# GpSimd takes the three partition sums and the LayerNorm roots of a GNN attention kernel, and the order of the last output group is changed

**Profile.** The page is one execution under the profiler, slowest core; times in us unless marked ns, Lnnn a source line. Parts: engine busy times, 40 slices in busy tenths (PEclk is TensorE's granted clock), DMA queues, the critical chain, the costliest instruction groups (busy, mean ns, idle before and its releaser), DMA issues.

```text
span 237.1 us, 2583 instructions; the slowest of 8 cores (233.7 to 237.1 us)
## 1 busy us (share of the span) xinstructions
PE 228.4 (96%) x1012; PEld 189.7 (80%) x1012; DVE 191.3 (81%) x223; ACT 123.3 (52%) x143; POOL 0.2 (0%) x4
## 2 busy tenths in 40 slices
PE   7799999999999999999999999999999999999990
PEld 7588888888888888888888888888888888888880
DVE  0775886979179999988898999987999999752584
ACT  2656686853145775663332955554555565343132
POOL 0000000000000000000000000000000000000000
PEclk9999999999999999999999999999999999999998
DMA  6999955000999885582401842404040000000022
GB/s 135 304 349 294 336 189 177 0 3 4 319 304 323 310 324 192 176 273 86 175 0 4 295 147 88 174 2 180 3 176 0 0 3 0 0 1 0 3 85 92
DMA packets 10286, 32.75 MB, mean 138 GB/s; under 512 B 801, under 2 KB 929, under 8 KB 8226
## 3 DMA queue, kind: packets, MB, share of 16 engines
q1 hardware_dynamic: 10130, 32.32, 40.4%
q10 hardware_dynamic: 144, 0.26, 0.3%
HBM read 31.53 MB, written 1.05 MB: 137 GB/s over the span
## 4 chain that ended last, share of the span: by engine, by line
PE 94%; DMA 3%; DVE 2%; ACT 0%; issue 0%
PE bank L258 29%; PE bank L260 29%; PE bank L259 29%; DMA xw_s<-xw_in 3%; PE bank L276 2%; PE bank L280 1%; PE bank L284 1%; DVE y L717 1%; DVE stats L723 0%; PE bank L382 0%; ACT xt_h L427 0%; DVE y L790 0%; PE bank L344 0%; PE bank L338 0%; DVE nt L743 0%
## 5 line engine op out<-in xcount | busy, mean ns | idle before, releaser
L260 PE MATMUL bank<-p_h,lo 128*128 128x512 f32 x128 | 49.9, 390 | 0.0
L258 PE MATMUL bank<-p_h,hi 128*128 128x512 f32 x128 | 49.9, 389 | 0.0
L258 PE MATMUL bank<-qp_h,hi 128*128 128x512 f32 x128 | 49.8, 389 | 0.0
L260 PE MATMUL bank<-qp_h,lo 128*128 128x512 f32 x128 | 49.8, 389 | 0.0
L259 PE MATMUL bank<-p_l,hi 128*128 128x512 f32 x128 | 49.8, 389 | 0.0
L259 PE MATMUL bank<-qp_l,hi 128*128 128x512 f32 x128 | 49.8, 389 | 0.0
L527 DVE TENSOR_TENSOR lo<-raw,hi 128x1024 fp32r<-128x1024 f32 x34 | 41.2, 1217 | 0.1
L409 ACT ACTIVATE hi<-raw 128x1024 fp32r<-128x1024 f32 x34 | 35.2, 1045 | 5.2 <-DMA raw<-keyT_in 5.2
L463 ACT ACTIVATE mag<-t_s 128x1024 f32<-128x1024 f32 (+1 forms) x17 | 17.2, 1012 | 34.1 <-DVE t_s L585 34.1
L479 ACT ACTIVATE p_h<-t_s 128x1024 fp32r<-128x1024 f32 (+1 forms) x17 | 17.2, 1010 | 32.8 <-PE bank L260 32.8
L585 DVE TENSOR_TENSOR t_s<-bank,adj_s 128x1024 f32<-128x1024 f32 (+1 forms) x17 | 19.7, 1158 | 10.8 <-DMA adj_s<-adj_in 6.6
(11 more groups left out here) (107 smaller groups left out, 241.0 us busy)
## 6 DMA issues: line engine op xcount, KB each, us to landing
raw<-keyT_in SPq DMA_DIRECT2D x8, 1024.0 KB, 11.4
adj_s<-adj_in SPq DMA_DIRECT2D x8, 1024.0 KB, 8.7
raw<-value_in SPq DMA_DIRECT2D x8, 1024.0 KB, 5.4
xw_s<-xw_in SPq DMA_DIRECT2D x3, 512.0 KB, 8.1
wk_s<-Wk_in SPq DMA_DIRECT2D x4, 256.0 KB, 9.7
raw<-WmT_in SPq DMA_DIRECT2D x1, 1024.0 KB, 18.1
raw<-Wv_in SPq DMA_DIRECT2D x1, 1024.0 KB, 7.3
y<-x_in SPq DMA_DIRECT2D x1, 1024.0 KB, 6.5
```

The source lines that it names most:

```text
L258: pe.matmul(dst, ah, bh, start=start, stop=False, skip_group_check=True)
L260: return pe.matmul(dst, al, bh, start=False, stop=stop, skip_group_check=True)
```

**Timings so far.**

- median of 3 runs: 237.48 us (237.27 to 237.75)
- the profiled execution's own time: 238.88 us
- its span on the slowest core: 237.1 us (the cores: 233.7 to 237.1)
- TensorE matmuls busy: 228.4 us, 96%
- VectorE busy: 191.3 us, 81%
- ScalarE busy: 123.3 us, 52%
- GpSimd busy: 0.2 us, 4 instructions
- chain of waits: TensorE 94%, DMA 3%, VectorE 2%

**Task.**

```
q = x @ Wq.T + bq;  k = key @ Wk.T + bk;  v = value @ Wv.T + bv        # x, key, value: (4096, 512), weights (512, 512)
scores = (q @ k.T) / sqrt(4096)
s = scores * adj                                                       # adj: (4096, 4096)
s = where(abs(s) < 1e-05, -1e9, s)
out = softmax(s, axis=-1) @ v @ Wm.T + bm
return layernorm(x + out, eps=1e-05)                                   # over the 512 columns
```

**Patch.**

- GpSimd adds over the partitions, with `partition_all_reduce` on 128x512 float32, three times: the bias row of the scores (instead of two matmuls and a ScalarE copy out of PSUM), the value-bias row (instead of two matmuls), and the softmax row sums (instead of eight matmuls of one column). After the last, VectorE multiplies the replicated sums by the identity and reduces them, to have each row's own sum in its partition, and takes the reciprocal; these three operations stand in VectorE's order ahead of the low parts of o.
- GpSimd takes the inverse root of the variance with one `pow` per group and computes the shift of the first three groups. ScalarE's roots and VectorE's Newton steps go. Epsilon enters the statistics as a third tuple.
- VectorE rounds all four pieces of Wq to their high parts (before: one of four).
- ScalarE rounds the q columns between the pieces of Wk, and VectorE takes their low parts in the same order.
- The output groups are made in the order 0, 1, 2, 3 first half, 3 second half. The last scaling and the last store are done in two halves; the second half is stored from ScalarE's queue.

```diff
@@ -56,23 +57,23 @@
 P_RING = 4
 MAGS = 2
 WARM_UP = 10
-R_AT = (2, 2)
 TURN_AT, SPREAD_AT = (2, 1), (2, 3)
 TURN_BANK, TOP_BANK = 0, 1
 WVM_BANKS = (4, 5, 6, 7)
 O_BANKS = (0, 2, 3, 4)
-BIAS_BANK, SUM_BANK = 5, 6
+
 WHOLE, HALVES = slice(0, D), (slice(0, D // 2), slice(D // 2, D))
-OUT_PARTS = [(0, WHOLE, 7), (1, WHOLE, 1), (3, HALVES[0], 6), (2, WHOLE, 5), (3, HALVES[1], 0)]
-STAT_SLOTS = (0, 1, 3, 2, 4)
+OUT_PARTS = [(0, WHOLE, 7), (1, WHOLE, 1), (2, WHOLE, 6), (3, HALVES[0], 5), (3, HALVES[1], 0)]
+STATS, EPS_TUPLE = 6, 3
+STAT_WIDTH = 2 * STATS + EPS_TUPLE
+EPS_AT = (STATS, STATS, STATS, 2 * STATS)
 WVM_SPLITS = {3: 1, 12: 2, 13: 3}
-BM_UNIT, ROW_HI_UNIT, ROW_LO_UNIT, X_UNIT = 3, 4, 5, 8
-ROW_SPREAD_TILE = 11
+BM_UNIT, X_UNIT = 3, 8
 def gnn_attention(nc, xw, x, adj, Wk, Wv, WmT, keyT, value, biases, bm, ident_in, out):
...
@@ -244,11 +239,13 @@
             sp.dma_start(y[:], x_t).then_inc(x_in, 16)
             for item in range(NB + 2 * START, ITEMS):
                 load_block(item)
-            for g in range(G):
-
-                sp.wait_ge(*((scaled, 1) if g == G - 1 else (normed, g + 1)))
+            for g in range(G - 1):
+                sp.wait_ge(normed, g + 1)
                 sp.dma_start(out_t[:, g], y[:, g]).then_inc(out_stored, 16)
+            sp.wait_ge(scaled, 1)
+            sp.dma_start(out_t[:, G - 1, HALVES[0]], y[:, G - 1, HALVES[0]]).then_inc(out_stored, 16)
             sp.wait_ge(out_stored, 16 * G)
+            sp.wait_ge(last_stored, 16)
         @block.tensor
         def _(pe):
...
@@ -295,13 +292,6 @@
                 pe.wait_ge(wk_lo, o + 1)
                 pe.wait_ge(q_lo, o + 1)
                 for d in range(C):
-                    if (o, d) == R_AT:
-
-                        pe.wait_ge(ones_done, 2)
-                        pe.wait_ge(q_bk_lo, 1)
-                        pe.matmul(bank[:, 7], ones_r[:], q_bk_h[:], start=True, stop=False, skip_group_check=True)
-                        pe.matmul(bank[:, 7], ones_r[:], q_bk_l[:], start=False, stop=True,
-                                  skip_group_check=True).then_inc(r_mm, 1)
                     mm = times(bank[:, d], (wk_h[:, o, cols(d)], wk_l[:, o, cols(d)]),
                                (q_h[:, o], q_l[:, o]), o == 0, o == C - 1)
                     if o == C - 1:
...
@@ -352,15 +342,6 @@
             for kt in range(KT):
                 j, piece = divmod(kt, PIECES)
                 v_h, v_l = parts(V0 + j)
-                if kt == ROW_SPREAD_TILE:
-
-                    pe.wait_ge(vb_hi, 1)
-                    pe.wait_ge(ones_done, 2)
-                    pe.wait_ge(wvm_lo, 2)
-                    pe.matmul(bank[:, BIAS_BANK], ones_r[:], vb_h[:], start=True, stop=False, skip_group_check=True)
-                    pe.wait_ge(vb_lo, 1)
-                    pe.matmul(bank[:, BIAS_BANK], ones_r[:], vb_l[:], start=False, stop=True,
-                              skip_group_check=True).then_inc(vb_spread, 1)
                 if kt in VALUE_FIRST:
                     pe.wait_ge(pl_done, VALUE_FIRST[kt] + 1)
                 if piece % PAIR == 0:
...
@@ -377,19 +358,10 @@
             pe.wait_ge(wvm_lo, C)
-            pe.wait_ge(summed, len(VALUE_UNITS) - 1)
-            for g in range(G):
-                mm = pe.matmul(bank[:, SUM_BANK, g:g + 1], sums[:, 0, cols(g)], ones[:, 0:1], start=True, stop=True,
-                               skip_group_check=True)
-            mm.then_inc(row_sums, 1)
             for k, (g, out_cols, to) in enumerate(OUT_PARTS):
-                if to == SUM_BANK:
-                    pe.wait_ge(rinv_done, 1)
-                if to == BIAS_BANK:
-                    pe.wait_ge(xb_done, G)
                 for d in range(C):
                     if k == 0:
                         pe.wait_ge(o_lo, d + 1)
...
@@ -428,21 +400,27 @@
             for c in range(1, C):
                 act.wait_ge(xw_in[c - 1], 16)
                 act.activation(xt_h[:, c], xt_s[:, c], ACT.Copy).then_inc(xt_hi, 1)
-                act.activation(wq_h[:, c], wq_s[:, c], ACT.Copy).then_inc(wq_hi, 1)
-            for o in range(C):
+
+            def round_wk(o):
                 act.wait_ge(wk_in[o], 16)
                 act.activation(wk_h[:, o], wk_s[:, o], ACT.Copy).then_inc(wk_hi, 1)
-            act.wait_ge(bias_in, 16)
-            for o in range(C):
+
+            def round_q(o):
                 act.wait_ge(q_done, o + 1)
                 act.activation(q_h[:, o], bank[:, 4 + o], ACT.Identity, bias=bias_c[:, 0, o:o + 1]).then_inc(q_hi, 1)
+
+            round_wk(0)
+            round_wk(1)
+            act.wait_ge(bias_in, 16)
+            round_q(0)
+            round_wk(2)
+            round_q(1)
+            round_wk(3)
+            round_q(2)
+            round_q(3)
             for item in range(WM):
                 for h in range(BLOCK_PAIRS):
                     split_pieces(item, h)
-            act.wait_ge(q_bk_done, C)
-            act.activation(q_bk_h[:], q_bk[:, C - 1], ACT.Copy).then_inc(q_bk_hi, 1)
-            act.wait_ge(r_mm, 1)
-            act.activation(r_rows[:], bank[:, 7], ACT.Copy).then_inc(r_done, 1)
             seed(0)
             for d in range(C):
                 act.wait_ge(qp_done, d + 1)
...
@@ -497,32 +475,43 @@
                     split_pieces(V0 + 1 + (w - 1) // BLOCK_PAIRS, (w - 1) % BLOCK_PAIRS)
                 if w in WVM_SPLITS:
                     split_wvm(WVM_SPLITS[w])
-                if w == ROW_HI_UNIT:
-                    act.wait_ge(vb_part, C + 1)
-                    act.activation(vb_h[:], vb[:], ACT.Copy).then_inc(vb_hi, 1)
-
-            act.wait_ge(ones_done, 3)
-            act.activation(dev[:, G:G + 1], eps[:], ACT.Sqrt).then_inc(dev_done, 1)
+
             for d in range(C):
                 act.wait_ge(o_done, d + 1)
                 act.activation(o_h[:, d], bank[:, O_BANKS[d]], ACT.Copy).then_inc(o_hi, 1)
-            def root(g):
-                act.wait_ge(var_ready, g + 1)
-                act.activation(dev[:, g:g + 1], mean_var[:, g, 1:2], ACT.Sqrt, bias=eps[:]).then_inc(dev_done, 1)
-
-            root(0)
             for g in range(G - 1):
-                if g == G - 2:
-                    root(G - 1)
                 act.wait_ge(shift_ready, g + 1)
                 act.activation(y[:, g], y[:, g], ACT.Identity, bias=shift[:, g:g + 1],
                                scale=rs[:, g:g + 1]).then_inc(normed, 1)
-                if g + 1 < G - 1:
-                    root(g + 1)
+            act.wait_ge(scaled, 2)
+            act.dma_start(out_t[:, G - 1, HALVES[1]], y[:, G - 1, HALVES[1]]).then_inc(last_stored, 16)
+            act.wait_ge(last_stored, 16)
+
+        @block.gpsimd
+        def _(pool):
+            pool.wait_ge(wq_lo, C - 1)
+            pool.memset(minus_half[:], -0.5).then_inc(half_set, 1)
+            pool.wait_ge(q_bk_done, C)
+            pool.partition_all_reduce(r_rows[:], q_bk[:, C - 1], P, ADD_PARTITIONS).then_inc(r_done, 1)
+            pool.wait_ge(vb_part, C + 1)
+            pool.partition_all_reduce(vb_rows[:], vb[:], P, ADD_PARTITIONS).then_inc(vb_spread, 1)
+            pool.wait_ge(summed, len(VALUE_UNITS) - 1)
+            pool.partition_all_reduce(row_sum, sums[:, 0], P, ADD_PARTITIONS).then_inc(row_sums, 1)
+            pool.wait_ge(half_set, 1)
+            for g in range(G):
+                one = slice(g, g + 1)
+                pool.wait_ge(var_ready, g + 1)
+                pool.tensor_tensor(rs[:, one], mean_var[:, g, 1:2], minus_half[:, one], ALU.pow).then_inc(root_done, 1)
+                if g < G - 1:
+                    pool.wait_ge(root_done, g + 1)
+                    pool.tensor_scalar(shift[:, one], mean_var[:, g, 0:1], rs[:, one], -1.0, ALU.mult,
+                                       ALU.mult).then_inc(shift_ready, 1)
         @block.vector
         def _(dve):
+            dve.memset(ones[:], 1.0).then_inc(ones_done, 1)
+
             def minus_hi(lo_part, whole, hi_part):
                 return dve.tensor_tensor(lo_part, whole, hi_part.bitcast(F32), ALU.subtract)
...
@@ -533,15 +522,12 @@
                 hi_part, lo_part = parts(item)
                 minus_hi(lo_part[:, two], raw[k][:, two], hi_part[:, two]).then_inc(piece_lo, 1)
-            dve.memset(ones[:], 1.0).then_inc(ones_done, 1)
-            dve.memset(ones_r[:].bitcast(F32), 1.0).then_inc(ones_done, 1)
-            dve.memset(eps[:], EPS).then_inc(ones_done, 1)
-            dve.wait_ge(wq0_in, 16)
-            dve.tensor_copy(wq_h[:, 0], wq_s[:, 0]).then_inc(wq0_hi, 1)
             for c in range(C):
+                dve.wait_ge(*((wq0_in, 16) if c == 0 else (xw_in[c - 1], 16)))
+                dve.tensor_copy(wq_h[:, c], wq_s[:, c]).then_inc(wq_hi, 1)
                 dve.wait_ge(xt_hi, c + 1)
                 minus_hi(xt_l[:, c], xt_s[:, c], xt_h[:, c]).then_inc(xt_lo, 1)
-                dve.wait_ge(*((wq0_hi, 1) if c == 0 else (wq_hi, c)))
+                dve.wait_ge(wq_hi, c + 1)
```

(144 more changed lines are left out.)

**Outcome.** The edit saved 0.54% of the run time.

| | before | after |
|---|---|---|
| median | 237.74 us (10 runs) | 236.43 us (10 runs) |
| ratio after / before | | 0.9946, 95% interval 0.9922 to 0.9970 |
| the profiled execution: time, span of the slowest core | 238.88, 237.1 us | 236.9, 234.9 us |
| TensorE busy | 228.4 us | 225.4 us |
| GpSimd busy | 0.2 us | 15.0 us |

The kernel is faster by 1.3 us (0.0054 of 237.7 us; the interval is 0.7 to 1.9 us). The profiled executions differ by 2.2 us in their spans. The metric is the slowest core, and which core that is depends on the first microseconds, so the stages are compared on all eight cores further down.

A forecast was written before the change was run, and what follows sets the result against it. TensorE, busy 96% of the span and carrying 94% of the chain of waits, was taken to set the time. The sum was 237.5 - 1.7 (matmuls) - 0.7 (tail) + 0.5 (stall) = 235.6 us, range 234.4 to 239.6.

The forecast's parts named there:

- the matmuls that go: TensorE's stream: two bias-row matmuls, two value-bias matmuls and eight row-sum matmuls removed, 0.46 + 0.46 + 0.79 = 1.7 us gained.
- the shorter end: Tail after the last aggregate: earlier last store and GpSimd power, less the second half's cost, 0.7 us gained.
- the stall in the head: Before the scores, TensorE waits 0.5 us for the bias row's GpSimd all-reduce, taken as 3 us.
- the store queue: Tail: last store issued at 234.4, scaling ended at 234.12; with group 2 ahead of group 3's halves, 0.3 us goes.
- the root: Tail, aggregate's end to scaling's start: 1.0 us becomes about 0.5 us with one GpSimd power and two handovers.
- the second half: Tail: the last scaling's second half costs perhaps 0.1 us more than one whole scaling.
- room for 2.5 us in the head: Bias-row all-reduce between q_bk and the seed may take 2.5 us; beyond that TensorE stalls one for one.
- the interleaved order brings q_bk later: Head: q_bk ends at about 27.5 instead of 26.1, as Wk pieces interleave.
- I take 3 us for the all-reduce: GpSimd all-reduce of 128x512, which no row has, assumed at 3 us, giving a 0.5 us stall.
- room for 3.5 us between the row sums and the low parts of o: Before the projection: sums added by 212.7, low parts begin at 217.95; 1.6 us new VectorE work leaves about 3.5 us.
- The rounding of Wq on VectorE hides: Head: VectorE's Wq roundings, 0.43 us each, hide behind TensorE's slower matmuls there.
- An all-reduce of about 6 us makes the kernel slower: Stalls TensorE 3.5 us in the head, 2.5 us before the projection, ending at 241.1 us; slower given 0.30.

**Why the prediction was right in its direction and where its sum was off.**

The prediction was 235.6 us (a gain of 1.9 us), in a range of 234.4 to 239.6; measured were 236.43 us and a gain of 1.3 us. Direction and range held. Of the three terms of the sum, the matmuls that go (1.7 us) and the shorter end (0.7 us) came out near their forecasts, and the stall in the head was mis-sized: 1.75 us, not 0.5.

Some names for what follows. The head makes q from x and Wq, then q' from q and Wk. The bias row of the scores is q times bk, here q_bk, added up over the partitions; it seeds the PSUM banks of the scores. The stretch is the time from the first Wk matmul to the first score matmul. A half-pace core is one on which matmuls of the first product came about 0.43 us apart for a while instead of 0.23; in both profiled executions the slowest core was such a one.

**The main cause of the gain** is shorter work behind the first score matmul: from there to the end of the span the kernel took 204.4 us before and takes 202.2 us now, on every core. With the old head put back and the rest of the change kept, the kernel took 235.32 us, a ratio of 0.9901. The parts, from the stages: two value-bias matmuls and eight row-sum matmuls out of TensorE's stream, 1.15 us; 0.17 us in the output products themselves, which was not forecast (0.09 us of it is the first output matmul, which took 0.32 us to the next one behind the row-sum matmuls and takes 0.23 us now); and 0.15 + 0.74 us between TensorE's last matmul and the end.

**The main cause of the gain's being small** is a wait that the new head puts in front of the scores: 1.75 us of TensorE, less 0.46 us for the two bias-row matmuls that went. On the half-pace cores it makes the stretch 12.64 us instead of 11.39.

Point by point:

- *The matmuls that go are worth 1.7 us (0.46 + 0.46 + 0.79).* Right as far as the traces show it: the stretch with two of the three groups is shorter by 1.15 us, where the sum had 1.25, and the third group is the 0.46 us that count against the wait.
- *The end gains 0.7 us: 0.3 for the store queue, 0.5 for the root, less 0.1 for the second half.* It gained 0.9 us. From the last aggregate to the scaling it takes 0.67 us instead of 1.0, so the power on GpSimd gives 0.33 us, less than forecast (the power of 128x1 alone takes 0.55 us). The second half costs 0.18 us. The store gives 0.74 us, more than the forecast 0.3: with the last group scaled and stored in one piece, about 0.5 us of it stayed. That is put down to the order of the groups, by which the last store no longer follows another one at once; the order was not tried alone. The halves with their second queue paid only for their own extra scaling, as the kernel takes the same with them and without them from the first score matmul to the end.
- *The all-reduce has room for 2.5 us in the head; beyond that TensorE stalls one for one.* This is the step that carried the most, and it held: an all-reduce of 4.11 us gave a wait of 1.75 us, so the room was 2.36 us if the wait grows one for one. Its first term, that the interleaved order brings q_bk later, held as well: 7.73 us from the first rounding of q instead of 6.53, which is 1.2 us; I had said 1.4, so the rest of the chain had 0.3 us less room than I gave it, and the two errors nearly cancel.
- *I take 3 us for the all-reduce, so a stall of 0.5 us.* This step failed. The 3 us was a guess that no row stood behind. Alone the all-reduce takes 3.23 to 3.25 us, near the guess. But in the head VectorE makes the low parts of the key pieces beside it, and then it takes 4.11 us. With VectorE held back until it had ended, the same instruction at the same place took 3.25 us on all cores. The stall was 1.75 us, not 0.5, and this error of 1.25 us is larger than the whole miss of 0.6 us in the gain. That the number came out as near as it did is partly luck: the end gave 0.2 us more than forecast and the output products 0.17 us that was not forecast, which brings the sum to a gain of about 1.0 us, and the remaining 0.3 us lies within the interval of the measurement.
- *At the end there is room for 3.5 us between the row sums and the low parts of o.* It held. With 3.23 us for the all-reduce of the row sums, the reciprocal that needs it ended at 217.46 and the first low part of o, the operand of the output products, started at 217.61, right behind its high part; TensorE went from the last value matmul (218.59) to the first output matmul (218.82) at its normal pace. VectorE is idle beside this one, which is why it was short.
- *The rounding of Wq on VectorE hides.* It held on the slowest core: from its first matmul on real data to the last Wk matmul TensorE waited for nothing.
- *An all-reduce of about 6 us makes the kernel slower.* It did not come to that, but the all-reduce in the head was longer than the one at the end, and my forecast had given them one length. The 241.1 us that this case gave lay outside the stated range, which ended at 239.6.

That the wait is a chain and not only the all-reduce was shown by taking each link away. With the bias row summed by matmuls again, TensorE's wait fell from 1.75 to under 0.1 us and the kernel took 235.56 us. With the all-reduce kept, and q rounded behind all of Wk as before, q_bk was ready 1.2 us earlier after the first rounding of q, the wait fell to 0.6 us, and the kernel took 235.22 us. Both medians are about 1 us below that of the change as it was made; their intervals (0.9864 to 0.9932 and 0.9846 to 0.9924) touch or overlap that of the change (0.9922 to 0.9970), and it is the stages in the traces that carry the reading. In the same series the kernel whose only edit was the undivided last store, and which keeps the wait, took 236.61 us. The interleaving was thus the costlier choice once the all-reduce stood behind q_bk. It has a good side: on cores where x and Wq came early, the old head waited for q and for q_bk (on core 1 before, the stretch was 12.91 us). But in the profiled executions those cores weren't the slowest.

**Why the spans of the profiled executions said 2.2 us and the times 1.3 us.** In both profiled executions the slowest core is one on which the first product runs at half pace. At full pace a group of four matmuls takes 0.91 us from its start to the next one's. Before, on core 2, three groups took 1.7 to 1.8 us each and a fourth 1.3; after, it was one full group and parts of two others. The first groups of the q product on that core (start, length), before:

```profile
7.53 2.05 PE L276 MATMUL bank<-xt_h,wq_h 128*128 128x512 f32 x4 [1.84 <-ACT xt_h L427]
9.37 1.91 PE L280 MATMUL bank<-xt_l,wq_h 128*128 128x512 f32 x4
11.08 1.91 PE L284 MATMUL bank<-xt_h,wq_l 128*128 128x512 f32 x4
12.79 1.46 PE L276 MATMUL bank<-xt_h,wq_h 128*128 128x512 f32 x4
```

and after:

```profile
7.51 1.17 PE L273 MATMUL bank<-xt_h,wq_h 128*128 128x512 f32 x4 [1.97 <-ACT xt_h L399]
8.51 1.75 PE L277 MATMUL bank<-xt_l,wq_h 128*128 128x512 f32 x4
10.06 1.91 PE L281 MATMUL bank<-xt_h,wq_l 128*128 128x512 f32 x4
11.77 1.24 PE L273 MATMUL bank<-xt_h,wq_h 128*128 128x512 f32 x4
```

The four groups took 6.55 us before and 5.33 us after (from 7.53 to 14.08, and from 7.51 to 12.84). So that core came to its Wk product 1.25 us earlier (20.11 instead of 21.36), which happens to be what the wait costs, and both kernels start the scores at 32.75. The other half-pace cores before, 5 and 7, took 10.8 and 10.6 us from their first q matmul to the first rounding of q, as core 2 after did (10.8). Against those the change is worth 2.2 - 1.25, about 1.0 us, and the measured 1.3 us (0.7 to 1.9) agrees.

**What to carry to other kernels.**

Moving a sum from TensorE to GpSimd takes its matmuls out of a busy stream, but puts the length of the GpSimd instruction into the chain of whoever needs the result: first read how much room there is between the producer and the consumer, and move only the sums that have more room than the instruction is long. Here the two with room gave 1.15 us, and the one in the head, with 2.4 us of room for 4.1 us of work, cost more than its two matmuls. Take the length with the neighbour at work: here a VectorE operation on two SBUF inputs that was running when the all-reduce came made it 0.85 us longer, and the next one was itself held up by 2 us.

**What the hardware showed that I had not expected.**

- A `partition_all_reduce` of 128x512 float32 takes 3.23 to 3.25 us with VectorE idle and 4.10 to 4.13 us with a VectorE operation on two SBUF inputs under way at its start, and a VectorE piece of 1.21 us that was started during it took 3.26 us. VectorE was held up for 2.05 us of the 3.12, not until its end, and an operation with one input in PSUM not at all. The Trainium skill, page "GPSIMD Engine Reference", section "Cross-partition — where GPSIMD wins", has 247.7 us for a `tensor_reduce` of 128x2048 along the partitions; a quarter of that, an estimate for 512 columns, would be 62 us. The all-reduce here takes about a twentieth of it, so that figure doesn't carry over to this instruction, and the measurement decides.
- The inverse root by `pow` on GpSimd takes 0.55 to 0.60 us for 128x1, and a `tensor_scalar` of the same size 0.26 us. Four VectorE operations and a root on ScalarE, with their handovers, took 1.0 us.
- The granted clock of the profiled core fell to 0.50 in the stretch from 9.5 to 12 us, which is the lower level, 1.2 GHz. Ahead of it TensorE had run the warming matmuls until 5.5 us and then stood idle for 2 us until the first piece of x had landed:

```profile
7.51:9.50 1.99, 1.99 (x7) 0.79 1.06 359
9.50:12.00 2.50, 2.50 (x7) 0.50 0.86 239
12.00:18.00 6.00, 6.00 (x27) 0.99 0.99 320
```

(columns: stretch, its length, TensorE busy and instructions, granted clock, DMA share, GB/s). In the kernel before, core 2 ran at the same half pace with a recorded clock of 1.00 (core 5 had 0.50 from 9 to 11 us), so the pace of the matmuls is the surer sign. In the two profiled executions the cores at half pace were those whose first matmul on real data came last (7.27 to 7.69 us); the others started by 7.12 us. That is no rule: with VectorE held back beside the all-reduce, a core that started at 7.28 us ran at full pace and one that started at 6.79 at half pace, and with the whole old head one that started at 6.22 ran at half pace. What decides between them was not tried.
